# One program block for the projections and the attention, in place of two

**Profile.** The page is one execution under the profiler, slowest core; times in us unless marked ns, Lnnn a source line. Parts: engine busy times, 40 slices in busy tenths (PEclk is TensorE's granted clock), DMA queues, the critical chain, the costliest instruction groups (busy, mean ns, idle before and its releaser), DMA issues. The chain is left out here.

```text
span 2644.2 us, 45760 instructions
## 1 busy us (share of the span) xinstructions
PE 2560.0 (97%) x16296; PEld 1693.0 (64%) x16296; DVE 1867.9 (71%) x2687; ACT 1312.8 (50%) x2427; POOL 1923.4 (73%) x1097
## 2 busy tenths in 40 slices
PE   4999999999999999999999999999999999999598
PEld 3888866666666666666666666666666666665375
DVE  5356567787877777777777777778777777770367
ACT  2354455555555555555555555555555555555213
POOL 1022368888888798889878889888788998888204
PEclk9999999999999999999999999999999999999798
DMA  5374565555567655555776555557665555555543
GB/s 188 94 225 161 206 175 114 117 116 117 117 140 180 141 120 113 120 120 117 149 176 144 116 117 124 117 117 149 171 150 116 120 121 116 117 112 108 174 143 127
DMA packets 192059, 361.10 MB, mean 137 GB/s; under 512 B 50402, under 2 KB 71584, under 8 KB 191840
## 3 DMA queue, kind: packets, MB, share of 16 engines
q0 software_dynamic: 55296, 201.35, 37.5%
q1 hardware_dynamic: 136544, 156.90, 18.3%
HBM read 97.48 MB, written 59.24 MB: 59 GB/s over the span
## 5 line engine op out<-in xcount | busy, mean ns | idle before, releaser
L215 DVE SCALAR_TENSOR_TENSOR p_run_max<-p_ring,p_aa_col,p_run_max 128x512 f32<-128x512 f32 x1720 | 1146.7, 742 | 345.9 <-PE p_ring L832 345.8
L940 ACT ACTIVATE p_probs_a<-p_scores 128x512 f32<-128x512 f32 x1536 | 826.4, 598 | 719.1 <-PE p_scores L885 687.6
L885 PE MATMUL p_scores<-p_q_hl,p_k_hl 64*128 64x512 f32 x6144 | 1158.2, 394 | 4.5 <-PEq L257 4.5
L1077 POOL TENSOR_TENSOR p_den_pool<-p_den_pool,p_probs_a 128x1024 f32<-128x1024 f32 x384 | 981.9, 2557 | 23.1
L885 PEld LDWEIGHTS p_scores<-p_q_hl,p_k_hl 64*128 64x128 f32 x6144 | 846.8, 185 | 140.6 <-issue 62.4
L885 PE MATMUL p_scores<-p_q_ext,p_k_ext 64*128 64x512 f32 x2048 | 699.5, 389 | 0.0
L895 PE MATMUL p_out<-p_probs_a,p_v 128*64 128x512 f32 x3072 | 685.8, 595 | 0.0
L832 PE MATMUL p_ring<-p_q_max,p_k_max 64*128 64x512 f32 x1780 | 676.5, 404 | 0.0
L1077 POOL TENSOR_TENSOR p_den_pool<-p_den_pool,p_probs_b 128x1024 f32<-128x1024 f32 x192 | 496.8, 2587 | 9.4
L895 PEld LDWEIGHTS p_out<-p_probs_a,p_v 128*64 128x64 f32 x3072 | 212.0, 137 | 413.4 <-issue 394.1
L1086 POOL DMA_DIRECT2D p_den_dma<-p_probs_a x288 | 252.5, 877 | 225.5 <-ACT p_probs_a L940 68.3
(11 more groups left out here) (129 smaller groups left out, 2032.3 us busy)
## 6 DMA issues: line engine op xcount, KB each, us to landing
p_den_dma<-p_probs_a POOLq DMA_DIRECT2D x320, 512.0 KB, 4.4
p_den_dma<-p_probs_b POOLq DMA_DIRECT2D x64, 512.0 KB, 4.6
q_scratch<-p_qk_st SPq DMA_DIRECT2D x32, 512.0 KB, 2.7
k_scratch<-p_qk_st SPq DMA_DIRECT2D x32, 512.0 KB, 2.7
p_k_hl<-k_scratch SPq DMA_DIRECT2D x32, 512.0 KB
p_q_hl<-q_scratch SPq DMA_DIRECT2D x32, 512.0 KB, 5.1
p_half<-x_in SPq DMA_DIRECT2D x8, 1024.0 KB, 11.4
v_scratch<-p_v_st SPq DMA_DIRECT2D x32, 256.0 KB, 2.2
```

The costliest lines, as they stand in the source:

```text
L215: return nc.vector.scalar_tensor_tensor(out=run_max[:, h, :], in0=scored, scalar=own, in1=run_max[:, h, :], op0=ALU.add, op1=ALU.max)
L885: last = nc.tensor.matmul(scores[:, jt % 2, h, :], weight, moving, start=(term == 0), stop=(term == 3))
L940: nc.scalar.activation(prob(jt)[:, h, :], scores[:, jt % 2, h, :], ACT.Exp, scale=0.25).then_inc(probs_ready, 1)
L1077: nc.gpsimd.tensor_tensor(den_pool[:, slot, :, :], before, prob(jt), ALU.add).then_inc(pool_added, 1)
```

**Starting point.**

- median of 3 runs: 2645.0 us (2644.93 to 2646.85)
- the profiled execution, its own time: 2646.0 us
- its span in the trace: 2644.2 us
- TensorE matmul busy: 2560.0 us (97%)
- GpSimd busy: 1923.4 us (73%)
- VectorE busy: 1867.9 us (71%)
- ScalarE busy: 1312.8 us (50%)

**Reference program.**

```python
x = x + conv0(gn(x))   # layer 0: attention over 4096 positions
x = x + conv1(gn(x))   # layer 1: a band of 63 taps across the channels

def conv0(fmap):       # 512 channels, 8 heads of 64
    q, k, v = (to_tokens(conv1x1(fmap, w, gain_in)) for w in (wq, wk, wv))
    AA = sum(q * q, axis=-1)
    qk = einsum('bid,bjd->bij', q, k)
    sim = -(AA[:, :, None] + AA[:, None, :] - 2.0 * qk) * scale
    out = einsum('bij,bjd->bid', softmax(sim), v)
    return conv1x1(from_tokens(out), wo, gain_out)
```

**Change tried.** The two blocks become one: each engine runs its part of the projections as a function, and then its part of the attention. Semaphores and PSUM tensors are allocated once for both; the projections use the PSUM banks of the attention (the accumulators are the score banks, the squared sums the output bank, the early ring the ring). Three waits take the place of the meeting on TensorE: the first scores wait until the accumulators have been read, the first ring uses until the last early maximum has been taken, and the first products with v until the last squared sums have been read. ScalarE gets one small Exp on 128x4 elements, right after the square root of the group statistics. The order of each engine's work is otherwise the same. The diff without the lines that only change their indent:

```diff
-        with ExitStack() as ctx:
-            def sem1(name):
-                return ctx.enter_context(nc.semaphore(name))
...
-            acc = ctx.enter_context(nc.psum_tensor("p1_acc", [P, 4, CH], F32))
-            aa_ps = ctx.enter_context(nc.psum_tensor("p1_aa", [P, CH], F32))
-            early_ring = ctx.enter_context(nc.psum_tensor("p1_early_ring", [P, RING, CH], F32))
+        exp_dummy = at(own + 47520, "p1_exp_dummy", [P, CT])
+        scores = shared.enter_context(nc.psum_tensor("p2_scores", [P, 2, 2, CH], F32))
+        ring = shared.enter_context(nc.psum_tensor("p2_ring", [P, RING, CH], F32))
+        out_ps = shared.enter_context(nc.psum_tensor("p2_out", [P, CH], F32))
+
+        acc = scores[:, :, :, :].rearrange("p j h n -> p (j h) n")
+        aa_ps, early_ring = out_ps, ring
...
-            block = ctx.enter_context(nc.Block())
...
-            @block.scalar
-            def _(act):
+        def project_scalar(act):
...
                 gn_scalar(act)
+
+            nc.scalar.activation(exp_dummy[:, :], sel_raw[:, 0:CT], ACT.Exp)
                 normalised_hi(0)
...
-            @block.tensor
-            def _(pe):
+        def project_tensor(pe):
...
-        with ExitStack() as ctx:
-            def sem2(name):
-                return ctx.enter_context(nc.semaphore(name))
...
-            block = ctx.enter_context(nc.Block())
+        block = shared.enter_context(nc.Block())
...
             @block.tensor
             def _(pe):
+            project_tensor(pe)
...
                 def bank_free(*use):
                     if place[use] < RING:
+                    wait(pe, max_read, taken(-1, LAST, BATCHES[LAST][1] - 1, 0))
                         return
...
                     if term == 0 and JT * tile + jt >= 2:
                         wait(pe, probs_ready, 2 * (JT * tile + jt - 2) + h + 1)
+                if tile == 0 and term == 0 and jt < 2:
+
+                    wait(pe, qk_lo_done, 2 * QK_STEPS - 3 + 2 * jt + h)
...
-                        if b == 0 and tile > 0:
+                    if b == 0:
                             wait(pe, out_copied, tile)
+                        wait(pe, aa_lo_done, QK_STEPS)
```

More of the change, by code:

```diff
@@ new lines, in projections_and_attention @@
+        mean = at(own + 47456, "p1_mean", [P, CT])
+        rstd = at(own + 47488, "p1_rstd", [P, CT])
+        exp_dummy = at(own + 47520, "p1_exp_dummy", [P, CT])
[4 more added lines that the diff above has]
+        aa_ps, early_ring = out_ps, ring
@@ new lines, in projections_and_attention @@
+        gn_ps = early_ring[:, 0, 0:2 * CT].rearrange("p (m s) -> p m s", s=2)
+        x_loaded = [[sem(f"p1_x_loaded{m}{half}") for half in "ab"] for m in range(CT)]
+        consts_loaded = sem("p1_consts_loaded")
+        ident_loaded = sem("p1_ident_loaded")
+        wv_loaded = [sem(f"p1_wv_loaded{c}") for c in range(CT)]
+        w_loaded = sem("p1_w_loaded")
+        sel_done = sem("p1_sel_done")
+        wv_hi_done = sem("p1_wv_hi_done")
+        wv_lo_done = sem("p1_wv_lo_done")
+        w_hi_done = sem("p1_w_hi_done")
@@ new lines, in projections_and_attention @@
+        w_lo_done = sem("p1_w_lo_done")
+        stats_done = sem("p1_stats_done")
+        gn_ready = sem("p1_gn_ready")
+        xn_done = sem("p1_xn_done")
+        xn_hi_done = sem("p1_xn_hi_done")
+        xn_lo_done = sem("p1_xn_lo_done")
+        qk_ready = sem("p1_qk_ready")
+        v_ready = sem("p1_v_ready")
+        v_done = sem("p1_v_done")
+        sq_done = sem("p1_sq_done")
+        sq_lo_done = sem("p1_sq_lo_done")
+        sq_used = sem("p1_sq_used")
+        qk_hi_done = sem("p1_qk_hi_done")
@@ new lines, in projections_and_attention @@
+        QK_STEPS = CT * NCH
+        LAST_PASS = QK_STEPS - NCH
+        TURN_STEP = LAST_PASS - 2
+        early_uses, early_in = [], [[] for _ in range(QK_STEPS)]
+        for s in range(3, TURN_STEP - 1):
+            for _ in range(3 if s < NCH else 4):
+                index = len(early_uses)
+                if index < UNITS:
+                    early_uses.append(("first", index // 2, index % 2))
+                    early_in[s].append(index)
+        early_in[TURN_STEP].append(len(early_uses))
@@ new lines, in project_tensor, with wait_bank, give, sum_squares @@
+        def project_tensor(pe):
+            pe.wait_ge(consts_loaded, 32)
+            gn_tensor(pe)
+            pe.wait_ge(gn_ready, 1)
+            def wait_bank(group):
+                before = group - 4
+                if before < 4 * NCH:
+                    wait(pe, v_done, before + 1)
+                else:
+                    wait(pe, qk_lo_done, before - 4 * NCH + 1)
+            for n in range(NCH):
+                for b in range(4):
+                    wait_bank(4 * n + b)
+                    places = slice(b * P, (b + 1) * P)
+                    for i in range(3 * CT):
+                        c, term = divmod(i, 3)
+                        if b == 0 and term == 0:
+                            if n == 0:
+                                pe.wait_ge(wv_lo_done, c + 1)
+                            pe.wait_ge(xn_lo_done, CT * n + c + 1)
+                        last = nc.tensor.matmul(acc[:, b, :],
+                                                (xn_lo if term == 2 else xn_hi)[n][:, c, places],
+                                                (wv_lo if term == 1 else wv_hi)[:, c, :],
+                                                start=(i == 0), stop=(i == 3 * CT - 1))
+                    last.then_inc(v_ready, 1)
+            def give(uses):
+                for index in uses:
+                    kind, *which = early_uses[index]
+                    if index >= RING:
+                        before, *of = early_uses[index - RING]
+                        if before == "first":
+                            pe.wait_ge(first_read, index - RING + 1)
+                        elif before == "next":
+                            pe.wait_ge(max_read, taken(-1, LAST, *of))
+                        else:
+                            pe.wait_ge(r_copied, 1)
+                    bank = early_ring[:, index % RING, :]
+                    if kind == "turn":
+                        pe.wait_ge(r_ready, 1)
+                        pe.wait_ge(ident_loaded, 16)
+                        nc.tensor.matmul(bank[0:2 * QB, 0:P], parts[:, :], neg_ident[:, :],
+                                         start=True, stop=True).then_inc(r_turned, 1)
+                        continue
+                    jt, h = which
+                    pe.wait_ge(q_pad_loaded, 32 if kind == "first" else 64)
+                    pe.wait_ge(km_loaded[jt // 4], 16 * KM_DMAS)
+                    nc.tensor.matmul(bank, k_max[:, jt * P:(jt + 1) * P], q_pad[:, h, :], start=True,
+                                     stop=True).then_inc(first_ready if kind == "first" else max_ready, 1)
+            def sum_squares(s):
+                pe.wait_ge(sq_lo_done, s + 1)
+                wait(pe, aa_lo_done, s)
+                nc.tensor.matmul(aa_ps[:, :], sel[:, :], sq_hi[:, :], start=True, stop=False)
+                nc.tensor.matmul(aa_ps[:, :], sel[:, :], sq_lo[:, :], start=False, stop=True).then_inc(sq_used, 1)
+            pe.wait_ge(sel_done, 1)
+            for s in range(QK_STEPS):
+                m, n = divmod(s, NCH)
+                for kind in range(2):
+                    if n == 0:
+                        pe.wait_ge(w_lo_done, 2 * m + kind + 1)
+                    wait_bank(4 * NCH + 2 * s + kind)
+                    for i in range(3 * CT):
+                        c, term = divmod(i, 3)
+                        last = nc.tensor.matmul(acc[:, (2 * s + kind) % 4, :],
+                                                (w_lo if term == 2 else w_hi)[:, m % 2, kind, c, :],
+                                                (xn_lo if term == 1 else xn_hi)[n][:, c, :],
+                                                start=(i == 0), stop=(i == 3 * CT - 1))
+                    last.then_inc(qk_ready, 1)
+                    if kind == 0 and s:
+                        sum_squares(s - 1)
+                    give(early_after(s, kind))
+            sum_squares(QK_STEPS - 1)
@@ new lines, in projections_and_attention @@
+        inv_row = at(own + 47232, "p2_inv_row", [2 * QB, 32])
+        scores_ready = sem("p2_scores_ready")
+        probs_ready = sem("p2_probs_ready")
+        probs_used = sem("p2_probs_used")
+        dma_added = [sem(f"p2_dma_added{s}") for s in range(2)]
+        pool_added = sem("p2_pool_added")
+        den_summed = sem("p2_den_summed")
+        den_turned = sem("p2_den_turned")
+        den_ready = sem("p2_den_ready")
+        den_read = sem("p2_den_read")
+        den_inverted = sem("p2_den_inverted")
@@ new lines, in projections_and_attention, with prob, pool_ops_through @@
+        inv_stored = sem("p2_inv_stored")
+        inv_loaded = sem("p2_inv_loaded")
+        out_copied = sem("p2_out_copied")
+        normalised = sem("p2_normalised")
```

(258 more changed lines are left out.)

1073 lines of the change are left out of this document (359 added, 714 removed).

**Predicted.** TensorE was taken to bound the kernel over most of the span; 4.6 us gained by the first attention batch, less at most a few tenths for the early Exp, gave 2640.4 us, 8 in 10 between 2637.8 and 2643.4.

**After the run.** About level: a run takes 0.2% less time than it did.

The changed kernel takes 2641.86 us (median of 22 runs, 2638.31 to 2647.04); the kernel before took 2647.22 us in the 22 runs beside them (2644.93 to 2657.51). The ratio is 0.998, 95% interval 0.9974 to 0.9985: faster by about 5 us, 4.0 to 6.9 by the interval. The profiled execution's span falls from 2644.2 to 2639.0 us.

A forecast was written before the change was run, and what follows sets the result against it.

The forecast's parts named there:

- Start of the scores: Passage from projections to attention: TensorE can begin scores at about 336 us instead of 340.11, after 4.51 us of waiting.
- The pace after it: First attention batch: VectorE sets the pace, 20 ring maxima at 0.674 us each, ending at 352.0 instead of 356.6.
- The clock: Behind TensorE's wait: granted clock 0.51 until about 346 us before; with no long idle it should stay full.
- The table load: Start of attention: the 1.28 us load at 339.92 goes, but was hidden anyway, as scores came later still.
- The early load of the Exp table: Before the first cast: the new early Exp's table load may delay it, costing at most a few tenths.
- The slower side: Clock drops behind VectorE, longer meeting ends attention, early load delays projections 1.28 us: about 2651 us; slower by over 0.2%: 0.04.
- Size: First attention batch ends at 352.0 instead of 356.6: a gain of 4.6 us.
- within 0.2%: Whole kernel: the changed time lies within 0.2% of the time before; chance 0.65.
- faster by more: Whole kernel: the change makes it faster by over 0.2%; chance 0.31.
- Everything behind follows TensorE and keeps the gain: After the first batch: all later work keeps the 4.6 us; SyncE's loads wait as before and are needed only later.

**Why the prediction came out as it did.**

The main cause of the gain is TensorE's wait of 4.51 us between the projections and the attention. Put back on TensorE alone, by a wait on one store in the changed kernel, it takes the whole gain away: ratio to the kernel before 1.0002 (0.9993 to 1.0011), where the change had reached 0.998 (0.9974 to 0.9985). The meeting of the other engines cost nothing that these runs show. The wait costs twice. First, the scores start late. Second, the granted clock behind it is low: 0.51 from 340 to 346 us, which is the lower of its two levels (1.2 of 2.4 GHz). When the wait was kept but filled with 14 matmuls that nobody reads, the clock stayed at 1.00 (2.4 GHz), and the first batch of attention ended 18.5 us after the last projection matmul, in place of 21.0 before and 16.1 in the changed kernel: about half of the 4.9 us is the clock, half the late start.

Point by point:

- Start of the scores: forecast at about 336 us, measured 336.25, behind VectorE's last early maximum.
- The pace after it: the forecast let VectorE, which has to finish the last projection subtract first, set the first batch, 20 reads from 338.51 on at 0.674 us each, to 352.0. Measured: from 338.63 on, 0.662 us each (13.24/20), without a gap, to 351.87. Before, VectorE had to wait for TensorE within the batch, as the timeline of that kernel shows (it then reads on from 346.48 to 356.59 us):

```profile
340.95 0.75 DVE L215 SCALAR_TENSOR_TENSOR p_run_max<-p_ring,p_aa_col,p_run_max 128x512 f32<-128x512 f32 x1 [2.44 <-PE p_ring L832]
...
342.62 1.41 DVE L215 SCALAR_TENSOR_TENSOR p_run_max<-p_ring,p_aa_col,p_run_max 128x512 f32<-128x512 f32 x2 [0.92 <-PE p_ring L832]
...
344.75 1.41 DVE L215 SCALAR_TENSOR_TENSOR p_run_max<-p_ring,p_aa_col,p_run_max 128x512 f32<-128x512 f32 x2 [0.73 <-PE p_ring L832]
```

  Counted from the last projection matmul, which ends at 335.60 us before and 335.78 after, the first read begins 2.50 us earlier (2.85 us in place of 5.35), and the 20 reads take 2.40 us less (13.24 in place of 15.64): together 4.90. TensorE's scores start 4.04 us earlier, so VectorE passes on only a part of that; this is why the gain is below the sum of the 4.5 us of idle time and the 2.5 us of the clock.
- The clock: forecast to stay full without the long idle; it is 1.00 in every window of the passage, in spite of two waits of 0.47 and 0.81 us. The Trainium skill's page "TensorE: Matmul & The Clock Gate", section "What's actually happening", says that the throttled state is the default and that activity releases it; the trace agrees, with 0.51 behind 4.51 us of idle time and 1.00 where the same wait was filled.
- The table load: forecast as hidden, so that its move brings nothing. With the early Exp left out the load of 1.28 us comes back ahead of the first exponential, and the first batch ends at 16.12 us after the projections in place of 16.09.
- The early load of the Exp table: the prediction allowed for a loss of at most a few tenths of a microsecond, which the traces do not show. The load fits into ScalarE's wait for the first normalised tile, and the first cast begins at 34.82 us, against 34.86 before. The last projection matmul ends at 335.10 to 335.78 us in the three traces with the early Exp and at 335.16 to 335.69 in the four without it. ScalarE's timeline in the changed kernel:

```profile
32.97 0.21 ACT L125 ACTIVATE p_root<-p_root 128x4 f32<-128x4 f32 x1 [8.73 <-DVE p_root L104]
33.20 1.28 ACT L447 ACT_TABLE_LOAD   x1
34.49 0.20 ACT L447 ACTIVATE p_exp_dummy<-p_sel_raw 128x4 f32<-128x4 f32 x1
34.82 2.18 ACT L443 CAST p_xn_hi<-p_half 128x512 fp32r<-128x512 f32 x4
```

- The slower side, for which the prediction named a clock that drops behind VectorE, a longer meeting at the end of the attention and projections delayed by 1.28 us: none of the three came. The clock is 1.00, GpSimd is idle for 3.76 us at that meeting before and after, and the projections end 0.18 us later in the two traces, which lies within the spread just given.
- Size: the forecast was 4.6 us, from a level of 2645.0 us. The first batch gives 4.9 by the two traces, the end of the attention 4.4, the timed runs 5.3 by their ratio (4.0 to 6.9). The absolute time, 2641.86 us, is 1.5 us above the forecast of 2640.4, since the level of the kernel before was 2647.22 in the runs beside it. The ratio of 0.998 lies on the bound between "within 0.2%" and "faster by more", and its interval on both sides of it.
- "Everything behind follows TensorE and keeps the gain": this step was too simple. It holds through the 32 tiles (4.67 us left at the last output copy), but the attention ends with GpSimd, which adds denominators and normalises, not with TensorE. The end of the changed kernel's attention, in the timeline:

```profile
2453.92 0.60 ACT L943 ACTIVATE p_out_raw<-p_out 128x512 f32<-128x512 f32 x1 [7.88 <-PE p_out L889]
...
2457.37 2.65 POOL L1075 TENSOR_TENSOR p_den_pool<-p_den_pool,p_probs_b 128x1024 f32<-128x1024 f32 x1
2459.67 1.56 POOL L1095 TENSOR_TENSOR p_out_norm<-p_out_raw,p_den_inv 128x512 f32<-128x512 f32 x1
...
2461.26 0.34 SPq L757 DMA_DIRECT2D o_scratch<-p_out_norm  x1
```

  ScalarE's copy of the last tile begins at 2453.92, and GpSimd still adds and normalises until 2461.23, when the store of the tile before the last is released. In the changed kernel 4.37 us are left at that point. In the kernel before with its wait filled, TensorE's gain was there at the last copy in both traces taken of it (2.45 and 2.41 us), and at most 0.14 us of it at the store; in the changed kernel with the wait filled they did arrive (2.41 us at the store). The timed runs agree with this (ratios to the kernel before of 0.9998, 0.9989 to 1.0007, and of 0.9987, 0.9978 to 0.9996), but their intervals overlap. In the two traces without a gain one denominator add in flight landed after 6.8 and 6.5 us, in place of 4.4 to 4.9, and GpSimd waited 1.50 and 1.18 us for it. It ran beside the load of the inverted denominators, issued 1.1 to 1.2 us behind it (2.3 to 4.1 in the other five traces). That the overlap is the cause is read from the traces only, and about 1 us of the loss stays open.

**What to carry to other kernels.**

A meeting of all engines is priced by the wait of the engine that bounds the kernel, and by what that wait does to its clock afterwards; here the second half cost as much as the first. A few matmuls without use in the wait gave it back at the first batch of the attention, though only one of two kernels kept it to the end. When a wait goes, look for the next engine in line: here VectorE's last projection subtract decided how much of the gain was left. And follow the gain to the engine that ends the stage, which need not be the one that bounds it.

**What was not expected of the hardware.**

- A switch of ScalarE's table cost the load and nothing else: the cast before it ends at 337.37 + 0.57 = 337.94 us, the load begins at 337.95, and the first exponential follows at 339.25, 0.02 us after the load's end. The Trainium skill's page "ScalarE: Activation LUTs", section "What ACT_TABLE_LOAD costs", gives 1283 ns for the load and about 2.66 us for a switch with the drain. The load agrees (1.28 us); the whole switch took 1.31 us here, and the measurement decides.
- GpSimd's lag behind TensorE is not a fixed distance. Counted from the start of a tile's output copy to GpSimd's first work on the next tile, it goes between 2.5 and 15.4 us within one execution of the changed kernel (2.5 and 15.0 before), and comes down again by itself, while TensorE keeps its pace (66.2 to 66.4 us from copy to copy, up to the last two). Its peaks stand at the start of the 9th, 17th and 25th tile (15.4, 14.2 and 13.3 us), where the kernel goes on to the next pair of heads; the other traces have peaks at the same tiles. What raises it there was not looked for.
